# A graph layer and a mixture of experts: four residual buffers, sums behind single blocks, and block outputs stored from ScalarE's queue

**Trace summary.** One profiled execution on the slowest core, in us unless ns is written; L12 is line 12 of the kernel. 1 busy time (PEld: TensorE's weight loads), 2 busy tenths in 40 slices (PEclk: granted clock), 3 DMA queues, 4 the chain that ended last, 5 costly groups with the idle time before them and its releaser, 6 DMA issues. The chain is left out here.

```text
span 1970.2 us, 34308 instructions
## 1 busy us (share of the span) xinstructions
PE 1695.7 (86%) x11751; PEld 1546.5 (78%) x11751; DVE 1343.4 (68%) x2919; ACT 908.8 (46%) x1521; POOL 751.6 (38%) x689
## 2 busy tenths in 40 slices
PE   6998988889999989999989999998999995677870
PEld 5887876689988889888888888888888885577760
DVE  3778778557777777777867777876777775355453
ACT  2544433345555545554444555554555552334430
POOL 2212213741112663221764233376233247472236
PEclk8999999889999999999999999999999997788995
DMA  6446433444344665545656544666554468698886
GB/s 200 141 148 223 142 101 102 152 143 139 119 136 135 212 203 170 178 143 163 208 184 207 164 145 153 205 202 208 190 163 127 145 230 281 210 310 261 274 293 191
DMA packets 233487, 359.74 MB, mean 183 GB/s; under 512 B 20529, under 2 KB 185313, under 8 KB 233185
## 3 DMA queue, kind: packets, MB, share of 16 engines
q1 hardware_dynamic: 208496, 290.37, 44.8%
q0 software_dynamic: 24576, 67.14, 10.2%
q10 hardware_dynamic: 240, 0.03, 0.0%
HBM read 344.88 MB, written 154.14 MB: 253 GB/s over the span
## 5 line engine op out<-in xcount | busy, mean ns | idle before, releaser
L613 POOL DMA_INDIRECT late<-ys,slot x256 | 261.0, 1019 | 191.6 <-issue 87.7
L1195 PE MATMUL O<-W_hi,act_hi 128*128 128x256 f32 x1024 | 303.8, 297 | 26.7 <-DVE act_lo L1024 26.1
L599 POOL DMA_INDIRECT xs<-late,slot x256 | 259.1, 1012 | 121.4 <-issue 74.1
L1024 DVE TENSOR_TENSOR act_lo<-y,act_hi 128x512 fp32r<-128x512 f32 x256 | 233.8, 913 | 86.9 <-ACT act_hi L708 85.0
L1196 PE MATMUL O<-W_lo,act_hi 128*128 128x256 f32 x1024 | 287.9, 281 | 0.0
L1197 PE MATMUL O<-W_hi,act_lo 128*128 128x256 f32 x1024 | 287.8, 281 | 0.0
L702 ACT ACTIVATE y<-y,cols 128x512 f32<-128x512 f32 x256 | 184.4, 720 | 195.2 <-DVE y L1019 193.9
L771 ACT ACTIVATE gelu<-F,b_of 128x256 f32<-128x256 f32 x340 | 142.8, 471 | 268.4 <-PE F L1197 234.4
L1130 DVE TENSOR_TENSOR gelu_lo<-gelu,gelu_hi 128x512 fp32r<-128x512 f32 x170 | 117.5, 691 | 202.7 <-ACT gelu_hi L776 202.6
L1195 PE MATMUL F<-bT_hi,w_in 128*128 128x256 f32 x680 | 217.3, 320 | 40.4 <-DMA w_in<-w1d 39.7
L1195 PE MATMUL A<-agg_hi,W_hi 128*128 128x512 f32 x512 | 212.6, 415 | 22.9 <-DVE y L1019 21.7
(11 more groups left out here) (166 smaller groups left out, 4031.2 us busy)
## 6 DMA issues: line engine op xcount, KB each, us to landing
w_in<-w1d SPq DMA_DIRECT2D x170, 512.0 KB
w_in<-w2d SPq DMA_DIRECT2D x170, 512.0 KB
xb<-xs SPq DMA_DIRECT2D x170, 256.0 KB
ys<-late SPq DMA_DIRECT2D x170, 256.0 KB
b_in<-b2d SPq DMA_DIRECT2D x170, 128.0 KB
x_in<-in_x_dram SPq DMA_DIRECT2D x32, 512.0 KB, 6.1
xn2d<-xn SPq DMA_DIRECT2D x32, 512.0 KB, 3.9
x2d<-x SPq DMA_DIRECT2D x32, 512.0 KB, 3.5
```

What stands on the lines that cost most here:

```text
L599: pool.indirect_dma_start(xs_dram[c % 2], bass.IndirectOffsetOnAxis(ap=slot[:, c % 3, t, k:k + 1], axis=0), xst[:, g % 3, b, :], None).the ...
L613: pool.indirect_dma_start(yg[:, u % 4, k, :], None, ys_dram[c % 2], bass.IndirectOffsetOnAxis(ap=slot[:, c % 3, (g - g0) * GB + b, k:k + 1 ...
L1024: dve.tensor_tensor(act_lo[:, J(g, j) % NA, :], y[:, J(g, j) % NA, :], act_hi[:, J(g, j) % NA, :].bitcast(F32), ALU.subtract).then_inc(S[" ...
L1195: pe.matmul(dst, hi, m_hi, start=start, stop=False, skip_group_check=True)
```

**Starting point.**

- median of 3 runs (lowest, highest): 1972.74 us (1971.35, 1973.35)
- the profiled execution: 1971.91 us, span 1970.2 us
- PE, DVE, ACT, POOL busy: 86%, 68%, 46%, 38% of the span
- DMA traffic: 359.74 MB in 233487 packets, 183 GB/s in the mean

**Reference program.**

```python
# x: 128 x 128 x 256, adj: 128 x 128 x 128
def gnn(x, adj):                       # H = 1024
    agg = eps * x + einsum('bnm,bmd->bnd', adj, x)
    h = silu(rmsnorm(agg @ W1 + b1, rms_weight))
    return h @ W2 + b2
def moe(tokens):                       # 16384 tokens, 8 experts, 256 -> 256 -> 256
    rw, re = top_k(softmax(tokens @ router_w.T), 2)
    rw = rw / rw.sum(-1)
    combine = zeros(N, 8).at[arange(N)[:, None], re].set(rw)
    out = tokens
    for e in range(8):
        h = gelu(tokens @ w1[e] + b1[e])
        out = out + combine[:, e:e+1] * (h @ w2[e] + b2[e])
    return out
x = x + gnn(layernorm(x))
x = x + moe(layernorm(x))
```

**Patch.**

- `res` holds four groups in place of two, and `late` grows from 8192 to 10240 elements a partition.
- The plan places sums tile by tile behind single blocks. After the graph iterations one tile is summed behind each block, from the sixth block behind the chunk's last; in the last chunk two tiles. What is left (12 tiles) is summed behind the last block. A group's residual is loaded four blocks ahead, its output stored one block after its last tile.
- Iteration 32, which has no graph group, counts double when chunk 3's blocks are spread: eight blocks in place of five. Chunk 0's blocks start one iteration later, and where an iteration runs fewer than four blocks its scatters are issued in the next one.
- The stores of the blocks' outputs are issued by ScalarE, after the block's activations; SyncE keeps the bias load.
- VectorE adds the previous block's bias ahead of the split of this block's gelu, no more behind it.
- In `block_rows` a partition holds two neighbouring rows (2 KB in one piece) in place of two rows 128 apart.
- The number of the expert and whether its weights are new are packed into one number, so SyncE loads one value per block in place of two.

```diff
-TAIL_COMBINE = 2
+GATHER_LAG = 6
+RES_AHEAD = 4
+FREE = 2
...
-            self.avail.append(it)
+            self.avail.append(it + (c == 0))
...
+            elif later:
+                room = [1 if i < NG else FREE for i in range(it, later[0])]
+                k = -(-left * room[0] // sum(room))
             else:
-                k = -(-left // (later[0] - it)) if later else left
+                k = left
...
+        for n in [m for m in range(self.blocks) if self.it_of[m] > NG]:
+            rate = 2 if n > last_of[-2] else 1
+            for _ in range(rate):
+                if u < GB * NG and n >= last_of[self.chunk_of_group[u // GB]] + GATHER_LAG:
+                    self.after.setdefault(n, []).append(u)
+                    u += 1
+        self.rest = list(range(u, GB * NG))
...
-            return dram[c % 2][k * BS:(k + 1) * BS, :].rearrange("(t p) d -> p t d", p=P)
+            return dram[c % 2][k * BS:(k + 1) * BS, :].rearrange("(p t) d -> p t d", p=P)
...
-                e = sp.value_load(expert_no[0:1, plan.row_of(n):plan.row_of(n) + 1], min_val=0, max_val=NE - 1)
-                new = sp.value_load(fresh[0:1, plan.row_of(n):plan.row_of(n) + 1], min_val=0, max_val=1)
-                known[n] = e, new
+                v = sp.value_load(load_no[0:1, plan.row_of(n):plan.row_of(n) + 1], min_val=0, max_val=2 * NE - 1)
+                known[n] = v % NE, v < NE
...
-                    for k in plan.outs_after(n):
-                        store_block(k)
+                    for o in plan.outs_after(n):
+                        after_taken(o)
+                    for g in plan.at(plan.store_after, n):
+                        store_group(g)
+                    for g in plan.at(plan.res_after, n):
+                        load_res(g)
...
-                for g in plan.at(plan.combine, it):
-                    sp.wait_ge(S["sum"], GB * (g + 1))
-                    sp.dma_start(out[g * GB:(g + 1) * GB, :, :].rearrange("b n d -> n b d"), res[:, g % 2, :, :]).then_inc(S[f"out{g % 2}"], 16)
+                for g in plan.at(plan.store_end, it):
+                    store_group(g)
+            for g in plan.store_last:
+                store_group(g)
+                if g + 4 in plan.res_last:
+                    load_res(g + 4)
...
-                for g, ts in scatter_halves(q)[4 if burst(q) else 2:]:
+                for g, ts in scatter_halves(q)[4 if burst(q) else 0:]:
...
+            def store_block(n):          # on ScalarE
+                c = plan.chunk_of[n]
+                if c >= 2 and n == plan.chunks[c][2]:
+                    g_end = plan.chunks[c - 2][0] + plan.chunks[c - 2][1]
+                    act.wait_ge(S["sum"], g_end * GB)
+                act.wait_ge(S["yb"], n + 1)
+                act.dma_start(block_rows(ys_dram, n), yb[:, n % 2, :, :]).then_inc(S[f"ys{n % 2}"], 16)
...
                 for k, m in enumerate(plan.at(plan.run, it)):
+                    for o in plan.outs_after(m):
+                        if o != m:
+                            block_out(o, A[out_bank(o)])
                     dve.wait_ge(S["gelu_hi"], m + 1)
...
-                    if k >= 1:
-                        for u in units[:1]:
-                            combine(u)
-                        units = units[1:]
-                for u in units:
-                    combine(u)
+                    for u in plan.at(plan.after, m):
+                        combine(u)
+                if it == plan.iterations - 1:
+                    for u in plan.rest:
+                        combine(u)
```

More of the change, by code:

```diff
@@ L71, in __init__ @@
             n, it = n + k, it + 1
[L73 to L85, removed]
@@ L86, in __init__ @@
-        self.iterations = max(self.combine) + 1
-        assert [g for i in sorted(self.combine) for g in self.combine[i]] == list(range(NG))
+        self.front, self.after, self.rest = {}, {}, []
+        self.combine, self.res_first, self.res_after = {}, {}, {}
+        self.store_after, self.store_end = {}, {}
+        last_of = [n0 + nb - 1 for _, _, n0, nb in self.chunks]
+        g = 0
+        for it in range(NG + 1):
+            if g == NG or self.it_of[last_of[self.chunk_of_group[g]]] >= it:
+                continue
+            u = list(range(GB * g, GB * g + GB))
+            self.combine[it] = self.res_first[it] = [g]
+            if it < NG:
+                self.front[it], u = u[:2], u[2:]
+            blocks = self.run[it]
+            for k, n in enumerate(blocks[1:]):
+                now = -(-len(u) // (len(blocks) - 1 - k))
+                self.after[n], u = u[:now], u[now:]
+            self.store_end[it] = [g]
+            g += 1
@@ new lines, in __init__ @@
+        u = GB * g
+        for n in [m for m in range(self.blocks) if self.it_of[m] > NG]:
[5 more added lines that the diff above has]
+        self.rest = list(range(u, GB * NG))
+        block_of = {u: n for n in self.after for u in self.after[n]}
+        end = self.blocks - 1
@@ new lines, in __init__ @@
+        loaded_at = 0
+        for h in range(g, NG):
+            first = block_of.get(GB * h, end)
+            self.combine.setdefault(self.it_of[first], []).append(h)
+            loaded_at = max(loaded_at, first - RES_AHEAD, *[n for n in self.store_after if h - 4 in self.store_after[n]])
+            if GB * h - 13 in self.rest:
+                loaded_at = None
+            if loaded_at is not None:
+                self.res_after.setdefault(loaded_at, []).append(h)
+            else:
+                loaded_at = end
+            if GB * h + GB - 1 in block_of and block_of[GB * h + GB - 1] < end:
+                self.store_after.setdefault(block_of[GB * h + GB - 1] + 1, []).append(h)
@@ L90, in row_of @@
+        self.iterations = it_end = self.it_of[end] + 1
+        stored = [h for n in self.store_after for h in self.store_after[n]]
+        self.store_last = [h for h in range(g, NG) if h not in stored]
+        self.res_last = [h for h in range(g, NG) if h not in [x for n in self.res_after for x in self.res_after[n]]]
     def row_of(self, n):
@@ L265, in gnn_moe_kernel @@
         b1_of = sb("b1_of", [P, KC, NBLK])
-        late = sb("late", [P, 8192])
+        late = sb("late", [P, 10240])
         xst = late[:, 0:3072].rearrange("p (s b d) -> p s b d", s=3, b=GB)
         yg = late[:, 3072:5120].rearrange("p (s k d) -> p s k d", s=4, k=2)
-        res = late[:, 5120:7168].rearrange("p (s b d) -> p s b d", s=2, b=GB)
-        yb = late[:, 7168:8192].rearrange("p (s t d) -> p s t d", s=2, t=BT)
+        res = late[:, 6144:10240].rearrange("p (s b d) -> p s b d", s=4, b=GB)
+        yb = late[:, 5120:6144].rearrange("p (s t d) -> p s t d", s=2, t=BT)
         W1_stage = late[:, 0:2048].rearrange("p (k h) -> p k h", k=KC)
@@ L300, in gnn_moe_kernel @@
         fresh_f = sb("fresh_f", [1, NBM])
-        expert_no = sb("expert_no", [1, NBLK], I32)
-        fresh = sb("fresh", [1, NBLK], I32)
+        load_f = sb("load_f", [1, NBM])
+        load_no = sb("load_no", [1, NBLK], I32)
         def bank(name):
@@ L318, in gnn_moe_kernel @@
                      "res_out", "norm_out", "stg0", "stg1", "stg2", "sc0", "sc1", "sc2", "rows0", "rows1",
-                     "w1_0", "w1_1", "w2_0", "w2_1", "b2_0", "b2_1", "b2_row", "ys0", "ys1", "res0", "res1",
-                     "yg0", "yg1", "yg2", "yg3", "out0", "out1"]:
[2 rows of a table added]
             sem(name)
@@ L424, in load_bias, with after_taken @@
                              b2_dram[bass.ds(e, 1), :, :].rearrange("e p f -> p e f"), cond=new).then_inc(S[f"b2_{n % 2}"], 16)
[L426 to L433, removed]
+            def after_taken(n):
                 m = plan.second_weights_after(n)
@@ L446, in after_turn, with load_res, store_group @@
                     load_rows(m)
+            def load_res(g):
+                if g >= 4:
+                    sp.wait_ge(S[f"out{g % 4}"], 16 * (g // 4))
+                sp.wait_ge(S["res_out"], 16 * (g + 1))
+                sp.dma_start(res[:, g % 4, :, :], x2_dram[g].rearrange("p (b d) -> p b d", b=GB)).then_inc(S[f"res{g % 4}"], 16)
+            def store_group(g):
+                sp.wait_ge(S["sum"], GB * (g + 1))
+                sp.dma_start(out[g * GB:(g + 1) * GB, :, :].rearrange("b n d -> n b d"), res[:, g % 4, :, :]).then_inc(S[f"out{g % 4}"], 16)
             load_x(0)
@@ L502, in _ @@
                 if late_n is not None:
-                    store_block(late_n)
+                    after_taken(late_n)
                 if 0 <= q < NG:
@@ L508, in _ @@
                     sp.dma_start(x2_dram[q], x2[:, :, :].rearrange("p b d -> p (b d)")).then_inc(S["res_out"], 16)
-                for g in plan.at(plan.combine, it):
[L510 to L513, removed]
+                for g in plan.at(plan.res_first, it):
+                    load_res(g)
                 for n in plan.rows_first(it):
@@ L541, in _ @@
                         load_first(m)
-                    for k in plan.outs_after(n):
```

(52 more changed lines are left out.)

**Effect.** Change in run time: -1.3%.

The changed kernel takes 1945.18 us (median of 4 runs, 1942.13 to 1951.29) against 1972.37 us before (4 runs, 1971.35 to 1973.35): 27.2 us less, ratio 0.9866 with a 95% interval of 0.9841 to 0.9891. The profiled execution has a span of 1944.0 us, 26.2 us under that of before.

What follows compares the result with a forecast made beforehand. TensorE was taken to set the pace until about 1600 us, with the gain in the last 370 us, where TensorE waits for weights and rows. 12 + 20 + 17 - 5 = 44 us off 1972.7 gave 1929 us, range 1909 to 1953.

Steps and rivals of the forecast that it cites:

- Nothing before 1600 us: Up to about 1600 us TensorE sets the pace; later first-chunk blocks and ScalarE's extra stores were to change nothing.
- Three blocks fill 12 us of the hole under the scatter: Iteration 32: three more blocks, about 4 us each, fill some 12 us of TensorE's 30.7 us wait for gathered rows.
- Half of the 39.7 us wait for first weights, 20 us, less 5 us for two sums behind each last block: Late stage: freed weight loads take back 20 us of TensorE's wait; two sums on ten last blocks cost about 5 us.
- The two causes that I named for this term: Late stage: sums spread behind blocks and stores off SyncE's queue free the weight loads, together 20 us.
- The 51 us of sums behind the last store become 34 us, 17 us less, with 12 tiles left: After the last block's store: 12 tiles left, 8 behind it; 6 us store, 23 us sums, 5 us output; 17 us less.

**Why the prediction came out high on the gain.**

The direction was right and 1945 us lay in the range of 1909 to 1953 us, but 44 us less (2.2%) were forecast and 27 us (1.3%) measured. The main cause of the 27 us is where the late sums and three blocks are placed. With the sums of the last groups placed again by iteration, two groups at a time, the kernel took 1960.1 us, so placing them tile by tile behind single blocks is worth 15 us, and nearly all of that is the end: 14 tiles in place of 20 left behind the last block, and no residual waited for there, 36.3 us in place of 51.2 us. With five blocks in place of eight in iteration 32, the one behind the last graph group, it took 1953.6 us, so the moved blocks are worth 8 to 9 us. With both undone it took 1970.5 us beside 1970.9 us for the kernel before.

- *Nothing before 1600 us.* This held as far as the traces show: the last graph group is 1.3 us earlier after. Inside, graph group 27 was 5.3 us later after than before, 2.4 us of it in the setup, and the three missing blocks won 6.5 us back. Counted from VectorE's first remainder of an activation, group 27 came after 1355.1 us before and after 1351.8 to 1358.1 us in the seven kernels with the changed early part, so the rest of the 5.3 us is no more than these traces differ among themselves.
- *Three blocks fill 12 us of the hole under the scatter.* This step failed. I priced a block at the 4 us of the late stage and took the hole, TensorE's wait for the scattered rows, for the reserve. The first late block came 75.8 to 76.0 us behind the last graph group with eight blocks and with five, so the hole's end is tied to the end of the graph iterations; what counts is how much shorter these get without the blocks. That was 7 us, 2.3 us a block.
- *Half of the 39.7 us wait for first weights, 20 us, less 5 us for two sums behind each last block.* From the first late block to the last bias addition it was 9.4 us less, not 15. I had put most of the 39.7 us down to SyncE standing in order for block outputs, sums and buffers. The trace of before bears that out for 22.8 us: four of the waits stand right behind a group's output stores and, in three of them, the residual loads that wait for these to land. What failed is to take the fall of one wait for time. The wait for first weights fell by 26.3 us, more than forecast, but that for second weights rose by 12.6 us, from 5.7 to 18.3 us, and SyncE's waits for sums and buffers were 24.7 us before and 28.7 us after. With both placements undone the wait for first weights was still only 18.8 us, and the kernel took as long as before. The two causes that I named for this term are not shown by the runs: with the sums by iteration the same stretch took 217.5 us, in the changed kernel 217.4 us, and with the stores back on SyncE nothing was lost (1941.8 us).
- *What I did not price:* after the change the residual load of a late group still waits in SyncE's queue for an earlier group's output store, now with the last blocks' weights behind it. The last block's output was ready 11.5 us after its gelu, where it was 3.2 us before; with the last two residual loads moved behind the weights it was 3.9 us. In that trace the stretch of the late blocks was 6.9 us shorter, but the kernel took 1943.1 us, 2 us less and inside the intervals, so its price in the whole time is not shown. The Trainium skill (DMA: Bandwidth & Descriptors, "Anatomy of one DMA", a section on transfers that GpSimd issues) says that a transfer's semaphore wait is spent on the issuing sequencer before dispatch; the trace agrees for SyncE, with three weight loads issued only after the 6.5 us.
- *The 51 us of sums behind the last store become 34 us, 17 us less, with 12 tiles left.* The direction and nearly the size were right: from the issue of the last store to the end it was 35.6 us (forecast 34), and this term measured 15.4 us. Two tiles placed behind the last block itself also come after it, so 14 were left. The 3.1 us a tile of before, from which I started, held more than the tiles: 13.3 us of VectorE's waits behind the last block were for residuals, and none were after.

In sum, 12 + 20 - 5 + 17 = 44 us became 1.4 + 9.4 + 15.4 = 26.2 us in the traces. The traces and the times agree on the last term. They differ on the other two: by the times the moved blocks are worth 8 to 9 us, and the 9.4 us of the middle belong to no edit that was undone. The middle stretch was 217.5 us with the sums by iteration, 217.4 us with five blocks, 216.8 us with pieces of 1 KB, 211.2 us with the stores on SyncE, and 222.3 us with both placements undone, against 226.8 us in the one trace of before. How much of the 9.4 us is chance of that trace, and how much the four buffers, the one value a block or the earlier bias addition, stays open. That the total fell into the range is in part luck, as only the last of the terms has its forecast size. The 2 KB pieces, which I left out of the sum, gave nothing: with pieces of 1 KB it took 1941.5 us.

**What to carry to other kernels.**

Work moved ahead of a stage that a fixed chain starts is worth what the iterations it leaves become shorter, not the idle time that it seems to fill. In a queue issued in one fixed order, look where a load that waits for a free buffer stands ahead of loads that wait for nothing: here placing the sums more finely left 28.7 us of such waits where there had been 24.7 us. A wait that falls in the trace is not yet time gained: look for the wait that rises in its place. The surest gain is to leave less behind the last block, and the trace shows how many tiles and which waits stand there.

**What the runs showed of the hardware.**

- Pieces of 2 KB in place of 1 KB for a quarter of the traffic (the blocks' rows and outputs, 170 x 0.5 MB of 360 MB): 190 thousand packets in place of 233 thousand, the same busy share of the 16 engines in 39 of 40 slices, and the times 1945.2 and 1941.5 us with overlapping intervals.
- A store lands later where the transfers are nearly full. A group's output of 512 KB, issued by SyncE, took 7.3 us in the median from issue to landing between 1690 and 1900 us of the changed kernel (4.7 to 10.7 us, with 285 to 366 GB/s moved), and 4.6 us between 1000 and 1600 us (4.3 to 9.9 us, with 176 GB/s). Up to 7.1 us of it is a wait in SyncE when the next load needs the buffer.
- The start is not fixed: the first remainder of an activation on VectorE came at 50.6 us in the one trace of before and at 52.3 to 56.6 us in the seven of the changed kernel and its variants, with as many instructions of each engine ahead of it. The cause is open.
